# Tap buffers filled by ScalarE with shifted DMA copies, transposes by DMA, and staged weights in a layer kernel on 8 cores

**Profile.** How to read it: one execution, slowest core, us unless ns; L and a number is a source line. 1 busy time by engine, 2 the same in 40 slices (tenths; PEclk the granted TensorE clock), 3 DMA queues, 4 the chain that set the end, 5 groups by cost and what they waited for, 6 DMA issues and landing times.

```text
span 2132.8 us, 85272 instructions; the slowest of 8 cores (2119.6 to 2132.8 us)
## 1 busy us (share of the span) xinstructions
PE 1919.1 (90%) x31130; PEld 1347.1 (63%) x31380; DVE 1396.4 (65%) x2907; ACT 1134.4 (53%) x2178; POOL 1475.8 (69%) x2124
## 2 busy tenths in 40 slices
PE   1278999999999999999999999999999999999985
PEld 0166666666666666666666666666666666666652
DVE  1235767677677767676777677666777776667653
ACT  0045555555555555655555555555555555565541
POOL 1146777777777777777777777777777777777753
PEclk9989999999999999999999999999999999999997
DMA  9512223433332333333323332333243333323311
GB/s 173 137 36 47 72 68 91 87 66 78 92 82 66 83 92 82 65 84 87 78 66 92 87 75 70 92 83 74 75 92 82 65 83 92 82 63 86 82 42 45
DMA packets 224183, 170.40 MB, mean 80 GB/s; under 512 B 152714, under 2 KB 203018, under 8 KB 223776
## 3 DMA queue, kind: packets, MB, share of 16 engines
q1 hardware_dynamic: 218208, 157.27, 30.6%
q0 software_dynamic: 5568, 7.67, 2.5%
HBM read 53.95 MB, written 33.55 MB: 41 GB/s over the span
## 4 chain that ended last, share of the span: by engine, by line
PE 59%; DVE 13%; issue 9%; DVEq 5%; DMA 5%; ACT 3%; ACTq 2%; SPq 2%; POOLq 1%; POOL 1%
PE D L326 20%; PE D L318 19%; DVE xr L669 3%; DMA xr<-ffn_WT 3%; PE PP L411 3%; DVEq L673 2%; PE D L335 2%; DVE st L674 2%; DVEq L661 2%; ACTq L838 2%; DVE gr L681 2%; DVE Sbd L700 2%; DVE st L782 2%; PE O L468 1%; PE PP L415 1%
## 5 line engine op out<-in xcount | busy, mean ns | idle before, releaser
L318 PE MATMUL D<-wf,hT 128*128 128x512 bf16 x1861 | 450.5, 384 | 46.0 <-DMA hT<-hb 27.5
L669 DVE TENSOR_TENSOR xr<-xr,D 128x512 f32<-128x512 f32 x384 | 262.1, 683 | 227.1 <-PE D L318 226.6
L817 ACT ACTIVATE hb<-xr,rs 128x1024 bf16<-128x1024 f32 x192 | 236.7, 1233 | 223.9 <-POOL rs L955 223.9
L318 PEld LDWEIGHTS D<-wf,hT 128*128 128x128 bf16 x2048 | 184.0, 98 | 236.4 <-issue 51.5
L960 POOL TENSOR_TENSOR xr<-xr,biasb 128x1024 f32<-128x1024 f32 x128 | 301.4, 2355 | 6.3 <-ACT hb L817 6.1
L326 PE MATMUL D<-hT,wq 128*128 128x128 bf16 x4096 | 256.7, 222 | 0.0
L326 PE MATMUL D<-hT,wg 128*128 128x128 bf16 x4096 | 254.2, 221 | 0.0
L852 ACT ACTIVATE EE<-PP 128x512 bf16<-128x512 f32 x256 | 152.8, 597 | 179.2 <-PE PP L415 157.3
L326 PEld LDWEIGHTS D<-hT,wg 128*128 128x128 bf16 x4096 | 232.3, 99 | 19.4 <-issue 12.9
L326 PEld LDWEIGHTS D<-hT,wq 128*128 128x128 bf16 x4096 | 240.6, 99 | 4.2
L318 PE MATMUL D<-wp,og 128*128 128x512 bf16 x961 | 230.7, 382 | 3.5 <-ACT EE L852 0.2
(11 more groups left out here) (153 smaller groups left out, 4223.8 us busy)
## 6 DMA issues: line engine op xcount, KB each, us to landing
xr<-x SPq DMA_DIRECT2D x64, 512.0 KB, 4.4
out<-xr SPq DMA_DIRECT2D x64, 512.0 KB, 3.0
tapA<-raw SPq DMA_DIRECT2D x192, 65.5 KB, 2.0
tapB<-raw SPq DMA_DIRECT2D x192, 65.5 KB, 2.1
tapA<-raw SPq DMA_DIRECT2D x192, 65.4 KB, 2.1
tapB<-raw SPq DMA_DIRECT2D x192, 65.4 KB, 2.1
xr<-ffn_WT SPq DMA_DIRECT2D x8, 512.0 KB, 8.6
wq<-wqT POOLq DMA_DIRECT2D x1, 2048.0 KB, 35.8
```

What stands on the lines that cost most here:

```text
L318: i = e.matmul(out=D[b][:, :], lhsT=act_T[:, cb, :], rhs=w[:, cb * C + nh * 512: cb * C + (nh + 1) * 512], start=(cb == 0), stop=(cb == 7))
L669: e.tensor_tensor(out=half, in0=half, in1=D[b][:, :], op=Alu.add).then_inc(s_dfree[b], 1)
L817: e.activation(out=hb[k][:, :], in_=xr[n % XB][:, :], func=Act.Identity, scale=rs[k][:, 1:2], bias=rs[k][:, 2:3]).then_inc(s_hb[k], 1)
```

**Starting point.**

| | us |
|---|---|
| median of 3 runs | 2130.43 (2128.8 to 2130.53) |
| the profiled execution | 2134.38, span 2132.8 on the slowest core |
| TensorE matmuls busy | 1919.1 (90%) |
| VectorE busy | 1396.4 (65%) |
| ScalarE busy | 1134.4 (53%) |
| GpSimd busy | 1475.8 (69%) |
| DMA queue q1 | 218208 packets, 157.27 MB, 30.6% of 16 engines |

**Computes.**

```python
x = x + 0.5 * ffn(layernorm(x))      # ffn: W + up_aux @ lora_up @ lora_down @ down_aux, and a bias
h = layernorm(x)
q = short_conv(h @ Wq.T, cwq)        # 16 heads of 64; four taps along the tokens
k = short_conv(h @ Wk.T, cwk)        # 4 heads of 64
v = short_conv(h @ Wv.T, cwv)
g = silu(h @ Wgate.T)
beta, gk = sigmoid(h @ Wbeta.T + b_beta), -exp(A_log) * softplus(h @ Wgk.T + dt_bias)
# q and k are l2-normalized; a scan over the tokens, state S of 64 x 64 for each head:
#   S = S * exp(gk);  S = S + beta * k (v - k S);  o = q S / 8
x = x + (rmsnorm(o) * g) @ Wproj.T
x = x + 0.5 * ffn(layernorm(x))
```

**Modification.**

- ScalarE evicts channel half 0 of each raw group straight into `tapA` (partitions 0 to 63) and half 1 into `tapB` (partitions 64 to 127): two evictions of 64 partitions instead of one of 128. One shifted DMA copy fills the other half of each buffer: two DMAs a group instead of four. Both buffers are double now, and the host swaps the convolution's weights of half 1 to match. VectorE, not GpSimd, carries the last three tokens over to the next tile.
- The second normalized tile is transposed by a DMA into one of two buffers `hTa`; TensorE's t2 and VectorE's copy are gone.
- TensorE runs p_e0 between the halves of q0; ScalarE copies nWk before it normalizes the second tile.
- The blocks of `ffn_WT` are staged in the memory of `wp` and `wg`, eight at once. The other weights are issued later, in order of use; the first tile of x comes early, with its statistics; waits for masks, bias and the convolution's matrices go to their first use.

```diff
@@ -163,13 +164,13 @@
 
         xr = [sb(f"xr{i}", [128, C], F32) for i in range(XB)]
         hb = {k: sb("hb" + k, [128, C], BF16) for k in "123"}
-        hT = {k: sb("hT" + k, [128, 8, 128], BF16) for k in "123"}
+        hT = {k: sb("hT" + k, [128, 8, 128], BF16) for k in "13"}
+        hTa = [sb(f"hTa{i}", [128, 8, 128], BF16) for i in range(2)]
         st = {k: sb("st" + k, [128, 12], F32) for k in "123"}
         mv = {k: sb("mv" + k, [128, 2], F32) for k in "123"}
         rs = {k: sb("rs" + k, [128, 4], F32) for k in "123"}
-        raw = [sb(f"raw{i}", [128, 12, HALO], BF16) for i in range(2)]
-        tapA = sb("tapA", [128, 12, HALO], BF16)
-        tapB = sb("tapB", [128, 12, HALO], BF16)
+        tapA = [sb(f"tapA{i}", [128, 12, HALO], BF16) for i in range(2)]
+        tapB = [sb(f"tapB{i}", [128, 12, HALO], BF16) for i in range(2)]
         kvc = [sb(f"kvc{i}", [128, 512], BF16) for i in range(2)]
         kt = sb("kt", [128, 256], BF16)
...
@@ -257,7 +262,7 @@
 
         PERIODS = range(-2, NT + 4)
         DENSE = [("kv", 0), ("q0", 0), ("wp0", -3), ("wp1", -3), ("ckv", 0), ("q1", 0), ("cq0", 0), ("f10", 1),
-                 ("f11", 1), ("cq1", 0), ("g0", 0), ("f20", -3), ("g1", 0), ("t2", 1), ("f21", -3)]
+                 ("f11", 1), ("cq1", 0), ("g0", 0), ("f20", -3), ("g1", 0), ("f21", -3)]
         turn = {}
         for p in PERIODS:
...
@@ -321,17 +326,20 @@
 
             def feature_major(kind, n, w, width, first):
                 b = open_group(kind, n)
-                for blk in range(4):
+                feature_blocks(b, range(4), n, w, width, first).then_inc(s_dfull[b], 1)
+
+            def feature_blocks(b, blks, n, w, width, first):
+                for blk in blks:
                     for cb in range(8):
                         i = e.matmul(out=D[b][:, blk * 128:(blk + 1) * 128],
                                      lhsT=w[:, cb * width + (first + blk) * 128: cb * width + (first + blk + 1) * 128],
-                                     rhs=hT["2"][:, cb, :], start=(cb == 0), stop=(cb == 7))
-                i.then_inc(s_dfull[b], 1)
-
-            def conv_channels(b, blks, first):
+                                     rhs=hTa[n % 2][:, cb, :], start=(cb == 0), stop=(cb == 7))
+                return i
+
+            def conv_channels(n, b, blks, first):
                 for blk in blks:
                     for pair in range(2):
-                        for half, tap in enumerate((tapA, tapB)):
+                        for half, tap in enumerate((tapA[n % 2], tapB[n % 2])):
...
-                i.then_inc(s_dfull[b], 1)
-
-            def transposes(n):
-                b = open_group("t2", n)
-                for cb in range(8):
-                    i = e.matmul(out=Db[b][:, cb * 128:(cb + 1) * 128], lhsT=hb["2"][:, cb * 128:(cb + 1) * 128],
-                                 rhs=ident[:, :], start=True, stop=True, is_transpose=True)
                 i.then_inc(s_dfull[b], 1)
 
             def k_transposes(n):
@@ -503,23 +504,26 @@
             for p in PERIODS:
                 a, n1, q, s, w = p, p + 1, p - 1, p - 2, p - 3
                 if live(a):
-                    e.wait_ge(s_hT["2"], upto(a))
+                    e.wait_ge(s_hT["2"], 16 * (a + 1))
                     e.wait_ge(s_v, upto(s - 1))
                     if a == 0:
                         e.wait_ge(ldkv, 32)
                     for cb in range(8):
-                        i = e.matmul(out=SB[:, 384:392], lhsT=hT["2"][:, cb, :], rhs=wbg[:, cb * 8:(cb + 1) * 8],
+                        i = e.matmul(out=SB[:, 384:392], lhsT=hTa[a % 2][:, cb, :], rhs=wbg[:, cb * 8:(cb + 1) * 8],
                                      start=(cb == 0), stop=(cb == 7))
                     i.then_inc(s_bg, 1)
                     feature_major("kv", a, wkv, 512, 0)
+                if live(a):
+                    if a == 0:
+                        e.wait_ge(ldq, 16)
+                    b = open_group("q0", a)
+                    feature_blocks(b, range(0, 2), a, wq, C, 0)
                 if live(q):
                     e.wait_ge(s_Et, upto(q))
                     e.wait_ge(s_pact, upto(q))
                     p_e0(q)
                 if live(a):
-                    if a == 0:
-                        e.wait_ge(ldq, 16)
-                    feature_major("q0", a, wq, C, 0)
+                    feature_blocks(b, range(2, 4), a, wq, C, 0).then_inc(s_dfull[b], 1)
                 if live(q):
                     e.wait_ge(s_EE, 6 * q + 1)
...
                     p_kq(q)
                 if live(a):
                     feature_major("g1", a, wg, C, 4)
-                if live(n1):
-                    e.wait_ge(s_hb["2"], upto(n1))
-                    transposes(n1)
                 if live(a):
                     e.wait_ge(s_attn, 2 * upto(q))
...
             e.memset(Sbd[:, :, :], 0.0)
-            e.memset(raw[0][:, :, 0:3], 0.0)
+            e.memset(tapA[0][0:64, :, 0:3], 0.0)
+            e.memset(tapB[0][64:128, :, 0:3], 0.0)
+            e.drain().then_inc(s_set, 1)
+            e.wait_ge(ldx[0], 16)
+            for nh in range(2):
+                e.bn_stats(out=st["1"][:, nh * 6:(nh + 1) * 6], in_=xr[0][:, nh * 512:(nh + 1) * 512])
+            e.drain()
+            e.bn_aggr(out=mv["1"][:, :], in_=st["1"][:, :]).then_inc(s_mv["1"], 1)
             for nh in range(2):
                 e.wait_ge(s_ltps, nh + 1)
...
@@ -645,16 +657,16 @@
                                     scalar1=0.5)
                 e.drain().then_inc(s_lt, 1)
             for cb in range(8):
-                e.wait_ge(ldwf, 16 * (cb + 1))
+                e.wait_ge(ldwf[cb], 16)
                 for nh in range(2):
                     e.wait_ge(s_dwps, 2 * cb + nh + 1)
                     e.scalar_tensor_tensor(out=wf[:, cb * C + nh * 512: cb * C + (nh + 1) * 512],
-                                           in0=xr[cb % XB][:, nh * 512:(nh + 1) * 512], scalar=0.5, in1=D[nh][:, :],
+                                           in0=stage[:, cb * C + nh * 512: cb * C + (nh + 1) * 512] if cb < 4 else
+                                           stage2[:, (cb - 4) * C + nh * 512: (cb - 4) * C + (nh + 1) * 512],
+                                           scalar=0.5, in1=D[nh][:, :],
                                            op0=Alu.mult, op1=Alu.add).then_inc(s_wf, 1)
-            e.wait_ge(ldm, 16 * NLDM)
-            e.tensor_tensor(out=dg[:, :, :], in0=id2[:, :].unsqueeze(1).broadcast_to((128, 48, 64)),
-                            in1=cw[:, :].unsqueeze(2).broadcast_to((128, 48, 64)), op=Alu.mult)
-            e.drain().then_inc(s_init, 1)
+            e.wait_ge(ldb, 16)
+            e.tensor_scalar_mul(out=biasb[:, :], in0=biasb[:, :], scalar1=0.5).then_inc(s_bias, 1)
 
             def stats(k, n):
...
                     s_level(q, 5)
-                if live(m):
+                if live(m) and m > 0:
                     e.wait_ge(ldx[m % XB], 16 * (m // XB + 1))
                     for nh in range(2):
                         e.bn_stats(out=st["1"][:, nh * 6:(nh + 1) * 6], in_=xr[m % XB][:, nh * 512:(nh + 1) * 512])
                     stats("1", m)
-                if live(a):
+                if p == -1:
+                    e.wait_ge(ldm, 16 * NLDM)
+                    e.tensor_tensor(out=dg[:, :, :], in0=id2[:, :].unsqueeze(1).broadcast_to((128, 48, 64)),
+                                    in1=cw[:, :].unsqueeze(2).broadcast_to((128, 48, 64)), op=Alu.mult)
+                    e.drain().then_inc(s_init, 1)
+                if live(a):
+                    e.wait_ge(s_raw["q1"], a + 1)
+                    e.wait_ge(s_qc, 2 * a)
+                    for tap, hr in ((tapA, slice(0, 64)), (tapB, slice(64, 128))):
+                        i = e.tensor_copy(out=tap[(a + 1) % 2][hr, :, 0:3], in_=tap[a % 2][hr, :, 128:131])
+                    i.then_inc(s_halo, 1)
                     gate_in("g0", a, 0)
                 if live(s):
                     e.wait_ge(s_cb, upto(s))
@@ -796,31 +818,25 @@
                     residual("f20", w, 0)
                 if live(a):
                     gate_in("g1", a, 1)
-                if live(n1):
-                    b = bank_of("t2", n1)
-                    e.wait_ge(s_dfull[b], nth("t2", n1) + 1)
-                    e.tensor_copy(out=hT["2"][:, :, :], in_=Db[b][:, :]).then_inc(s_hT["2"], 1)
-                    e.drain().then_inc(s_dfree[b], 1)
 
         def act_program(e):
             e.preload_act_table_set("natural_log_exp_and_others")
             e.wait_ge(ldc, 16 * NLDC)
             e.activation(out=bgrow[:, 8:12], in_=bgrow[:, 8:12], func=Act.Exp).then_inc(s_negA, 1)
-            e.wait_ge(s_init, 1)
+            e.wait_ge(s_set, 1)
 
             def normalize(k, n):
                 e.wait_ge(s_rs[k], upto(n))
-                if k != "2":
-                    e.wait_ge(s_hT[k], 16 * upto(n - 1))
-                else:
-                    e.wait_ge(s_hT[k], upto(n - 1))
```

(128 more changed lines are left out.)

3 lines of the change are left out of this document (removed).

**Predicted.** TensorE was taken to bound the steady part. From 2130.4 us, 77 for the tiles and 48 for the start came off and 10 for evictions and the transpose went on: about 2015 us, range 1985 to 2048.

**Effect.** Slower: a run takes 6.9% more time than it did.

The changed kernel takes 2277.07 us (median of three runs, 2275.03 to 2279.36) against 2130.43 us (median of three, 2128.8 to 2130.53): a ratio of 1.0691, 95% interval 1.0667 to 1.0716. It is 147 us slower, where 115 us faster was forecast.

What follows compares the result with a forecast made beforehand.

Steps and rivals of the forecast that it cites:

- The other engines have gaps: Steady part: TensorE, busy nine tenths, sets the time; ScalarE or DMA work counts only where it makes TensorE wait.
- ScalarE is about half busy ... I count 0.1 to 0.2 us a tile given back.: Each tile: three second evictions on ScalarE (1.8 us) and one more DMA transpose, mostly covered; 10 us lost in all.
- The forecast's way to end slower: Each tile: transpose queues in SyncE, its 3.9 us stands open, 2.7 us lost; 2255 us; slower by over 0.2%: 0.04.
- Together 1.2 us a tile.: TensorE, each tile: second tile's transposes (0.54 us) and waits for nWk and EE go; 77 us over 64 tiles.
- a wait for nWk: TensorE's wait, 0.42 us a tile, behind a normalize that ScalarE now does after the nWk copy; forecast to go.
- a wait for EE: TensorE's wait, 0.24 us a tile; forecast to go, with half of a dense group put in front of it.
- 54 us less: Start: first dense matmul at about 33 us instead of 86.83, by eight staging buffers, held-back weights and early statistics.
- I count 48 us of it: Start: part of the 54 us gain counted in the kernel time, as later weights follow closely behind their first use.

**Why the prediction was wrong.**

**"The other engines have gaps": the step that failed.** The forecast put the work that moves to VectorE at nothing, without a reason, because TensorE was the busy engine. But the change moves the copies that carry the last three tokens to the next tile from GpSimd to VectorE, ahead of the read-out of g0. The first falls into GpSimd's bias addition (2.36 us) and takes 2.14 us instead of 0.2. It stands in front of the attention products, which were ready only 0.5 us before TensorE needed them. So TensorE waits 2.8 us in every steady tile. Behind that wait its granted clock falls from 2.4 to 1.2 GHz in 45 of 57 tiles, where the next eight matmuls take up to 3.4 instead of 1.9 us: 1.14 us more on average over all tiles. This is the main cause of the loss. With the copies put back on GpSimd, and all else of the change kept, the kernel took 2078 to 2085 us instead of 2277: some 195 us less, more than the whole loss. With the copy alone moved to VectorE in the kernel before, that kernel went from 2130 to 2220.55 us. There the transposes still stood in front of the products as cover, the wait was 1.5 us, and the clock fell in one tile only.

**Why the copy waits.** It is not its size or its place alone: written as a reduction over an axis of one element, at the same place, it takes 0.21 us, and the kernel 2093 us. In the five tiles in which the copy began outside the bias addition, it took 0.18 or 0.19 us. The Trainium skill has this on the page "SBUF — State Buffer", section "Who interferes with whom": VectorE and GpSimd share one pair of ports, a copy can take it in a two-port mode, whoever comes second waits for the whole instruction of the first, and `tensor_reduce` on this chip never contends. The trace agrees for the bias addition: every long copy ends within 0.1 us of it, one that began 0.02 us ahead of it took 0.19 us, and of 64 reductions none took more than 0.210 us. That the two-port mode is what holds the copy was not measured by itself.

**"ScalarE is about half busy ... I count 0.1 to 0.2 us a tile given back."** The three second evictions and the added DMA transpose did almost no harm: with both kept and only the token copies moved back, TensorE waits 0.41 us a tile for VectorE, and from 300 to 1900 us under 2 us in all for an eviction or the tap copies by DMA. The forecast's way to end slower was the transpose arriving late, 2255 us. The time came near that by luck and by another way. In the steady part TensorE does not wait for that transpose.

**"Together 1.2 us a tile."** This was the forecast of a tile: transposes, a wait for nWk and a wait for EE gone. The three are gone, but they do not add up in full. Counted from the start of a tile (medians, token copies on GpSimd), TensorE was ready for the products that wait for VectorE 1.0 us sooner, and VectorE's attention products ended only 0.24 us sooner, more than the spare time makes up for: 0.41 us comes back as a wait. The typical tile there is 29.98 us against 30.55 (medians), 0.57 us less; the remaining 0.2 us has no cause that was shown. The forecast read TensorE's cover as free: TensorE was busy nine tenths of the time, and yet VectorE was about half a microsecond from setting the pace at this point.

**"54 us less" for the first dense matmul** was near: 39.5 instead of 86.8 us is 47 us. **"I count 48 us of it" was not.** Tile 0 starts only 26 us early and tile 5 only 12 us (18 us with the token copies on GpSimd, so 6 of the 14 us lost between the two belong to the main cause). The forecast took the later weights to cost nothing but their own lateness. In these runs GpSimd's drain did not return before the DMAs that GpSimd itself had issued had landed: the normalization of tile 0 stands 20.4 us until wg is in, and an inverse factor of the next period 15.5 us until wp is in. With the load of wp issued right behind that of wg, this drain held until 81.3 us, 0.4 us after wp landed; with that of wg issued later it held only until 57.2 us, 0.3 us after the last load ahead of it had landed. The hold moves with the load. Each way the kernel took 2074 to 2077 us (one run each), hardly less than the 2078 to 2085 us without the move, so little of the start's shortfall was won back by it.

**The sum as it came out.** 2.80 us of wait and 1.14 us of lower clock a tile, less the 1.20 us that was forecast to go, is 2.74 us; measured are 2.75 us a tile (33.47 less 30.72). So close a match is partly luck: for the kernel with the token copies on GpSimd the same sum gives 1.20 - 0.41 = 0.79 us less, and 0.60 was measured. Whether the landings of the loads can be hidden altogether was not tried.

**What to carry to other kernels.**

A tiny instruction moved to another engine has to be read at its place in that engine's order: what runs beside it, what stands behind it, and how much time that has to spare. A small VectorE copy can be held until a large GpSimd instruction ends, here 2.14 us instead of 0.2, so place it where GpSimd is idle or nothing that is waited for follows, or try a form that is not held, as the reduction here. And where work is taken off the busiest engine, look first at which other engine was nearly late at that point: the trace of before showed attn ready 0.5 us ahead of its use.

**What the runs showed of the hardware that was not expected.**

- A VectorE copy of 64 x 36 bf16 elements takes 0.18 to 0.20 us, or up to 2.30 us when it begins inside a GpSimd addition of 128x1024 f32 (2.36 us); a reduction of the same elements took 0.20 to 0.21 us in all 64 cases. Not every GpSimd instruction holds the copy: with the copies late in VectorE's order, one that began inside a 128x1 step of 0.57 us took 0.19 us.
- TensorE idle for 0.9 us in each tile kept its granted clock at 1.00 from 300 to 1900 us, and idle for 1.5 us it lost it in one tile. Idle for 2.8 us it came back at 2.4 GHz, and in 45 of 57 tiles fell to 1.2 GHz soon after, in the period shown within 0.9 us, for most of eight 128x512 matmuls. With the 1.14 us that this costs on average, the wait costs four tenths more than it lasts. The Trainium skill, page "TensorE: Matmul & The Clock Gate", section "What's actually happening", has the two levels and says that they follow from how busy the engine was; the trace agrees, with 1.00 before the wait and 0.56 in the stretch of f21, though a wait as long left f21 at the higher level in 12 of the 57 tiles.
- A drain on GpSimd returned 0.2 to 0.4 us after GpSimd's own DMA landed, in five places: 68.3 and 117.2 us in the changed kernel, 81.3 us with the load of wp early, and 57.2 and 79.9 us with that of wg late (the second half of wq landed at 56.9; wg was issued at 59.9 and under way for 19.8 us).
